# Centring the query and key weights on ScalarE and the value weights on VectorE, with the first sequence turned in two banks

## The diff under test

ScalarE now takes all three weight means before the two bias scalings, then centres the query and the key weights in two instructions. VectorE centres the value weights alone, in one instruction placed behind the second sequence's statistics. The first sequence's two transposes write to `bank_t` and `bank_o[0]`. ScalarE copies out the first half, and VectorE the second, between the second sequence's means and the third sequence's statistics. The projection of the first sequence waits for both.

```diff
-            for n in range(2):
+            for n in range(3):
                 nc.scalar.activation(w_means[:, n], w_raw[:, n], ACT.Copy, scale=-1.0 / D,
                                      accum_out=w_neg_mean[:, n:n + 1]).then_inc(w_mean_ready, 1)
             ...
-            nc.scalar.activation(w_means[:, 2], w_raw[:, 2], ACT.Copy, scale=-1.0 / D,
-                                 accum_out=w_neg_mean[:, 2:3]).then_inc(w_mean_ready, 1)
-            act.wait_ge(w_mean_ready, 3)
-            nc.scalar.activation(w_cen[:, 2, 0:D], w_raw[:, 2], ACT.Identity, bias=w_neg_mean[:, 2:3]).then_inc(w_v_centred, 1)
+            act.wait_ge(w_mean_ready, 2)
+            for n in range(2):
+                nc.scalar.activation(w_cen[:, n, 0:D], w_raw[:, n], ACT.Identity, bias=w_neg_mean[:, n:n + 1]).then_inc(w_qk_centred, 1)
 ...
             def xnT_out(b, u):
+                if b == 0:
+                    act.wait_ge(first_tile_ps, 1)
+                    nc.scalar.activation(xnT[:, 0, 0:P], bank_t[:, 0:P], ACT.Copy).then_inc(xnT_ready, 1)
+                    return
 ...
             def centre_weights():
                 dve.wait_ge(wqkv_loaded, 16)
-                dve.wait_ge(w_mean_ready, 2)
-                nc.vector.tensor_tensor(w_cen[:, 0:2, 0:D], w_raw[:, 0:2], w_neg_mean[:, 0:2].unsqueeze(2).to_broadcast([P, 2, D]),
-                                        ALU.add).then_inc(w_qk_centred, 1)
+                dve.wait_ge(w_mean_ready, 3)
+                nc.vector.tensor_scalar(w_cen[:, 2, 0:D], w_raw[:, 2], w_neg_mean[:, 2:3], None, ALU.add).then_inc(w_v_centred, 1)
             def prologue():
 ...
+                stats1(1, 1)
                 centre_weights()
-                stats1(1, 1)
                 normalise1(0, 0)
                 dve.wait_ge(st1_done, 2)
                 means1(1, 1)
+                dve.wait_ge(xnT_ps, 1)
+                nc.vector.tensor_copy(xnT[:, 0, P:S], bank_o[0][:, 0:P]).then_inc(second_half_ready, 1)
                 stats1(2, 0)
 ...
-                pe.wait_ge(w_qk_centred, 1)
+                pe.wait_ge(w_qk_centred, 2)
 ...
             def transpose_xn(b, u):
+                if b == 0:
+                    pe.wait_ge(first_tile_ready, 1)
+                    nc.tensor.transpose(bank_t[:, 0:P], xn[:, 0, 0], ident[:]).then_inc(first_tile_ps, 1)
+                    pe.wait_ge(xn_ready, 1)
+                    nc.tensor.transpose(bank_o[0][:, 0:P], xn[:, 0, 1], ident[:]).then_inc(xnT_ps, 1)
+                    return
 ...
             def project(b, u):
                 pe.wait_ge(*xnT_of(b))
                 if b == 0:
                     pe.wait_ge(wqk_ready, 1)
+                    pe.wait_ge(second_half_ready, 1)
```

More of the change, by code:

```diff
@@ L210, in sandwich_block @@
         first_tile_ready = sem("first_tile_ready")
+        first_tile_ps = sem("first_tile_ps")
+        second_half_ready = sem("second_half_ready")
         blocks_ready = sem("blocks_ready")
@@ L551, in xnT_out @@
                     return
+                if b == 0:
+                    act.wait_ge(first_tile_ps, 1)
+                    nc.scalar.activation(xnT[:, 0, 0:P], bank_t[:, 0:P], ACT.Copy).then_inc(xnT_ready, 1)
+                    return
                 act.wait_ge(xnT_ps, b + 1)
-                if not isinstance(b, int) or b >= 2:
+                if b >= 2:
                     act.wait_ge(s_ps, b - 1)
@@ L1085, in transpose_xn @@
                     return
[L1086 to L1089, removed]
+                if b == 0:
                     pe.wait_ge(first_tile_ready, 1)
+                    nc.tensor.transpose(bank_t[:, 0:P], xn[:, 0, 0], ident[:]).then_inc(first_tile_ps, 1)
+                    pe.wait_ge(xn_ready, 1)
+                    nc.tensor.transpose(bank_o[0][:, 0:P], xn[:, 0, 1], ident[:]).then_inc(xnT_ps, 1)
+                    return
+                pe.wait_ge(xn_ready, b + 1)
+                pe.wait_ge(xnT_ready, b)
                 for j in range(J):
-                    if b == 0 and j == 1:
-                        pe.wait_ge(xn_ready, 1)
                     last = nc.tensor.transpose(bank_t[:, j * P:(j + 1) * P], xn[:, u, j], ident[:])
@@ L1101, in project @@
                 pe.wait_ge(*xnT_of(b))
-                if isinstance(b, int) and b == 0:
+                if b == 0:
                     pe.wait_ge(wqk_ready, 1)
+                    pe.wait_ge(second_half_ready, 1)
                 nc.tensor.matmul(bank_q[:, 0:S], wqk_bias[:, 0:D], xnT[:, u], start=True, stop=True).then_inc(qw_ps, 1)
```

## The program it belongs to

```python
x = x + _layernorm(_L0_attn_ref(_layernorm(x), Wq, bq, Wk, bk, Wv, bv))
x = x + _layernorm(_L0_ffn_ref(_layernorm(x), w_gate, w_up, w_down))
# attention: softmax(Q K^T / sqrt(128)) V, with Q, K, V = x W^T + b
# feed-forward: (silu(x w_gate^T) * (x w_up^T)) w_down^T, int32 weights times 1/127
```

## Where the time went without the edit

| quantity | value |
|---|---|
| median of 3 runs | 111.92 us (111.84 to 111.97) |
| the profiled execution's own time | 111.74 us |
| its span in the profile | 109.9 us |
| TensorE matmul busy | 103.5 us (94%) |
| VectorE busy | 89.7 us (82%) |
| ScalarE busy | 84.6 us (77%) |
| GpSimd busy | 56.8 us (52%) |
| granted TensorE clock | 9 tenths or more in each of the 40 slices |

### Profiler output for the unedited kernel

How to read it: one execution, slowest core, us unless ns; L and a number is a source line. 1 busy time by engine, 2 the same in 40 slices (tenths; PEclk the granted TensorE clock), 3 DMA queues, 4 the chain that set the end, 5 groups by cost and what they waited for, 6 DMA issues and landing times.

```text
span 109.9 us, 2453 instructions
## 1 busy us (share of the span) xinstructions
PE 103.5 (94%) x689; PEld 93.4 (85%) x689; DVE 89.7 (82%) x289; ACT 84.6 (77%) x321; POOL 56.8 (52%) x125
## 2 busy tenths in 40 slices
PE   6889999999999999999999999999999999999950
PEld 6868799999999999999997769999999999988940
DVE  0588997689989899999989989999999993736271
ACT  5533769899999999998989999877676767676540
POOL 4265456675867778544326108782424242424680
PEclk9999999999999999999999999999999999999999
DMA  1899600306733050300000034323535353202053
GB/s 54 244 341 380 246 3 7 88 11 87 271 12 92 1 95 4 70 25 3 6 0 0 0 118 158 98 108 95 191 98 194 101 191 95 96 5 91 15 173 111
DMA packets 10991, 10.93 MB, mean 99 GB/s; under 512 B 1505, under 2 KB 9057, under 8 KB 10977
## 3 DMA queue, kind: packets, MB, share of 16 engines
q1 hardware_dynamic: 10688, 10.50, 31.7%
q10 hardware_dynamic: 288, 0.26, 0.7%
HBM read 7.08 MB, written 3.68 MB: 98 GB/s over the span
## 4 chain that ended last, share of the span: by engine, by line
PE 79%; DVE 7%; POOL 3%; DMA 3%; ACT 3%; issue 1%; SPq 1%; POOLq 0%
PE bank_o L1148 11%; PE bank_p L1203 9%; PE bank_o L1203 7%; PE bank_q L1105 7%; PE bank_k L1124 6%; PE bank_v L1111 6%; PE bank_s L1124 6%; PE bank_p L1137 6%; PE bank_q L1185 5%; PE bank_k L1185 5%; PE bank_v L1185 5%; PE bank_s L1185 4%; DMA x_sb<-in_L_attn_x 3%; POOL rs_y L480 2%; DVE xn L894 2%; PE bank_t L1094 2%
## 5 line engine op out<-in xcount | busy, mean ns | idle before, releaser
L462 POOL TENSOR_TENSOR rstd_all<-var_all,minus_half 128x4 f32<-128x4 f32 (+1 forms) x24 | 22.6, 942 | 7.7 <-ACT square_o L534 3.9
L1148 PE MATMUL bank_o<-cv,pT 128*128 128x129 f32 x128 | 17.9, 282 | 0.0
L1148 PEld LDWEIGHTS bank_o<-cv,pT 128*128 128x128 f32 x128 | 15.5, 191 | 0.7 <-ACT pT L572 0.7
L545 ACT ACTIVATE square_x<-x_sb,neg_mean 128x128 f32<-128x128 f32 x32 | 12.6, 402 | 0.5 <-DVE x_sb L852 0.5
L1203 PEld LDWEIGHTS bank_o<-wdT,hid 128*128 128x128 f32 x96 | 11.8, 192 | 0.6
L572 ACT ACTIVATE pT<-bank_p 128x512 f32<-128x512 f32 x16 | 9.6, 597 | 3.1 <-PE bank_p L1137 3.0
L1203 PE MATMUL bank_o<-wdT,hid 128*128 128x128 f32 x96 | 11.8, 275 | 0.0
L483 POOL TENSOR_TENSOR y_out<-y_out,x_sb 128x256 f32<-128x256 f32 x6 | 4.4, 729 | 13.8 <-ACT y_out L615 13.8
L1203 PEld LDWEIGHTS bank_p<-wdT,hid 128*128 128x128 f32 x84 | 10.5, 191 | 0.6
L923 DVE SCALAR_TENSOR_TENSOR hid<-silu_g,bank_s 128x512 f32<-128x512 f32 x12 | 8.1, 678 | 3.3 <-ACT silu_g L624 3.2
L923 DVE SCALAR_TENSOR_TENSOR hid<-silu_g,bank_k 128x512 f32<-128x512 f32 x12 | 8.2, 684 | 3.1 <-ACT silu_g L624 3.1
(11 more groups left out here) (131 smaller groups left out, 277.4 us busy)
## 6 DMA issues: line engine op xcount, KB each, us to landing
x_sb<-in_L_attn_x SPq DMA_DIRECT2D x3, 512.0 KB, 6.5
xn_rows<-xn_blocks SPq DMA_DIRECT2D x6, 256.0 KB, 2.0
xn2T_all<-xn_rows SPq DMA_DIRECT2D x6, 256.0 KB, 2.7
out_x<-y_out SPq DMA_DIRECT2D x6, 256.0 KB, 2.1
rstd_bc<-rstd_rows SPq DMA_DIRECT2D x5, 256.0 KB, 3.8
xT_sb<-in_L_attn_xT SPq DMA_DIRECT2D x2, 512.0 KB, 6.6
wguT_int<-in_L_ffn_w_gate_upT SPq DMA_DIRECT2D x1, 384.0 KB, 7.8
out_x<-y_out SPq DMA_DIRECT2D x3, 128.0 KB, 2.0
```

Of the source, the lines that this page charges most:

```text
L462: nc.gpsimd.tensor_tensor(rstd, var, minus_half[:, 0:var.shape[1]], ALU.pow).then_inc(rstd_ready, 1)
L545: last = nc.scalar.activation(square_x[:, u, j:j + 1], x1_sb[:, t, :], ACT.Square, bias=neg_mean[:, t], accum_out=ssq_x[:, u, j:j + 1])
L1148: last = nc.tensor.matmul(bank_o[u][:, j * (D + 1):(j + 1) * (D + 1)], pT[:, u, t, j * P:(j + 1) * P], cv[:, u, t, 1:D + 2], start=(t == 0 ...
```

## Measured

About level: a run takes 0.23% more time than it did.

The changed kernel took 112.25 us (median of 19 executions, 111.92 to 113.83) against 111.91 us (111.67 to 112.22, also 19) for the kernel before. The ratio is 1.0023 with a 95% interval of 1.0012 to 1.0034, so the change costs 0.26 us (0.13 to 0.38). Four of the 19 took 113.6 us or more; the ratio leaves them out, and so do the medians further down that are said to be without executions above 113 us. The other 15 have a median of 112.13 us. The profiled execution took 111.92 us with a span of 110.1 us, against 111.74 and 109.9 before. The granted clock of the head's stretches was 1.00 in both traces.

A forecast was written before the change was run, and what follows sets the result against it. It took TensorE to bound the kernel (79% of the chain of waits); later transposes, less the split copy's gain, and VectorE's late value-weight copy summed to 0.43 us lost, giving 112.3 us, 8 times in 10 between 111.9 and 112.6.

The forecast's parts named there:

- VectorE's program order: VectorE in the head: copy of the second half waits for the second transpose; statistics, means and value-weight copy come only then.
- A loss in the head reaches the end.: Whole kernel: behind the head it is matmul after matmul until the seam, so a microsecond lost there reaches the end.
- The query and key weights are centred near 5.65 us, and the product is 0.5 later.: ScalarE in the head: centring done at about 5.65 us, before 5.12; query-key product about 0.5 later.
- VectorE's value centring moves the first normalisation to about 5.95, and the transposes end 0.25 later.: VectorE in the head: centring of some 0.25 us moves normalisation from 5.73 to about 5.95; transposes end some 0.25 later.
- The split copy gives back 0.1 to 0.2 us.: Behind the transposes: half a sequence copied per engine, instead of a whole on ScalarE (0.38), gives back 0.1 to 0.2 us.
- The first projection starts 0 to 0.1 us later.: TensorE in the head: first projection into `bank_q` starts 0 to 0.1 us later than before, a near tie.
- how the kernel could be faster: Head: `bank_q` some 0.1 us sooner, value copy still arriving under it; about 111.8 us; faster by over 0.2%: chance 0.12.
- Statistics, means and value copy take 0.92 us behind VectorE's copy.: VectorE, behind its half copy ending near 7.2: third sequence's statistics, means and value-weight copy take 0.92 us, as before.
- The value weights are copied by 8.12 us and `bank_v` begins near 8.16, 0.43 us late.: Head: value-weight copy ends near 8.12 us; products into `bank_v` begin near 8.16, before 7.73; 0.43 us lost on TensorE.

## Looking back

### Why the prediction was right, and where its steps missed

The main cause is VectorE's program order, and the prediction named it. VectorE's copy of the second half of the first sequence waits for the second transpose. Behind it, in order, stood the third sequence's statistics and means and then the copy of the value weights. That copy ended at 7.77 us instead of 7.32, TensorE's first value product waited for it, and the stretch from the first projection to the first scores grew from 1.81 to 2.13 us. With the split copy alone, and the weights centred as before, the stretch was also 2.13 us and the kernel took 112.19 us for 111.83. With the value-weight copy moved ahead of those statistics, the rest of the change kept, the stretch was 1.78 us and the loss was gone: 111.83 us for 111.83, without executions above 113 us. The measured ratio of the change is 1.0023 (1.0012 to 1.0034), or 0.26 us; the prediction was 112.3 us, or some 0.4 us.

The Trainium skill, page "Trainium Architecture — The Big Picture", section "What this means for kernel authors", says that the engines are independent processors and that work on one doesn't block another unless a semaphore stands between them. The trace agrees, and shows the price of adding one: the new wait on the second transpose left VectorE idle for 0.30 us ahead of its copy, and all that stood behind the copy on VectorE moved with it.

Point by point:

- "A loss in the head reaches the end." Right. The scores were 0.20 us later in the trace of the change, and the last operation on VectorE 0.19 us later (107.50 for 107.31). The seam and the second phase took nothing off it.
- "The query and key weights are centred near 5.65 us, and the product is 0.5 later." Right: 5.59 us (4.91 + 0.68), and the product at 5.74 for 5.27.
- "VectorE's value centring moves the first normalisation to about 5.95, and the transposes end 0.25 later." Wrong. The normalisation began at 5.57 us instead of 5.73, and the second transpose ended at 6.59 for 6.71. Part of this is luck with the data: the second sequence had landed by 4.82 us in this trace and at 5.20 in that of before. The statistics and the 0.27 us centring were done by 5.49, and GpSimd's power, which the normalisation also needs, ended at 5.53. The rest is a term that was too large. In the whole change with one more warm-up matmul, where the data landed later (by 5.12), the normalisation began 0.59 us behind the start of those statistics (5.12 to 5.71), for 0.50 before (5.23 to 5.73). By these traces, as an estimate, the centring would have cost 0.09 us with data as late as before, and not 0.22.
- "The split copy gives back 0.1 to 0.2 us." Wrong: it gave nothing. From the end of the second transpose to the start of `bank_q` it was 0.48 us before (6.71 to 7.19) and 0.48 after (6.59 to 7.07), and 0.47 or 0.48 in the four other traces with the split copy. The copy itself was shorter, 0.29 for 0.38 us, but `bank_q` started 0.15 us behind it (6.92 to 7.07), where it had started 0.04 to 0.06 us behind ScalarE's copy.
- "The first projection starts 0 to 0.1 us later." It started 0.12 us earlier, because the transposes were that much earlier. (0.25 late less 0.1 to 0.2 given back is 0.05 to 0.15, too, and not 0 to 0.1.) The prediction had said how the kernel could be faster: an early start of `bank_q`, and a value-weight copy that still arrives under it. The first half came true. The second did not: the copy ended at 7.77 us, and TensorE stood still for it.
- "Statistics, means and value copy take 0.92 us behind VectorE's copy." Right: 6.84 to 7.77 us, 0.93. They began while the copy was still recorded as running (to 6.92), so they ended 0.85 us behind it.
- "The value weights are copied by 8.12 us and `bank_v` begins near 8.16, 0.43 us late." Mis-sized. The copy ended at 7.77 us: 0.28 us of the difference is VectorE's half copy, which ended at 6.92 and not near 7.2, and 0.07 the overlap just told. The product began at 7.83 us for 7.73. Its weight loads, which before ran from 7.51 us under the projection, now began only at 7.82, so it also took longer (0.71 for 0.61) and ended at 8.54 for 8.34. The loss in the trace is 0.20 us: the stretch is 0.32 longer, and the earlier start of `bank_q` gives back 0.12. The 0.43 held a late transpose that didn't come.

That the forecast is so near to 112.25 us is in part luck. This median counts the four executions above 113 us; the other 15 have a median of 112.13, which is 0.22 us above the kernel before. The ratio gives 0.26, the two profiled executions 0.18 (111.92 for 111.74). All of this is about half of the 0.43 in the prediction's sum. When the first data land and how fast the head's matmuls run vary by some tenths between executions. The 0.12 us that `bank_q` was early in one trace is within that: in the other kernels with the late query-key product it began at 7.10, 7.17, 7.18 and 7.30 us, and at 7.81 in the one profiled at 113.6 us. The stretch from `bank_q` to the scores is the steadier figure: 2.13, 2.13 and 2.14 us in the three kernels with the split copy ahead of the statistics and the value-weight copy behind them, and 1.78 to 1.81 us in four others, the kernel before among them (the one profiled at 113.6 us is left out).

What the later query-key product costs by itself isn't settled below 0.2 us. It isn't free of effect: in the changed kernel the chain of waits in the head runs through it. But from the start of the normalisation to the end of the second transpose it was 0.98 us before and 0.98 to 1.06 in the four traces with the split copy and the head's matmuls fast (1.02 in the change), so it took 0.08 us there at most. With the split copy taken out and one more warm-up matmul this stretch was 1.37 us (5.46 to 6.83), as the query-key product took 0.70 us there. Even so that kernel's ratio to the kernel before is 1.0002 (0.9983 to 1.0021).

### What to carry to other kernels

Before a copy is split between two engines, look at what stands behind it on the second engine. A wait put ahead of other work delays all of that work, and here it delayed a copy on which TensorE depended by 0.45 us, to save 0.09 us of copying. Where such a split is wanted, put the next operand that TensorE needs directly behind it and the statistics after that. Here this took the loss away, and gained nothing over the single copy. To compare two traces whose first data landed at different times, measure a stretch between two events on the critical engine, not the absolute time of one.

### What the runs showed of the hardware that was not expected

A handoff isn't the same length each time. In the kernel before, TensorE's matmul began 0.04 us after ScalarE's one copy of the first sequence (7.15 to 7.19 in the chain of waits), and in the changed kernel 0.04 to 0.06 us after VectorE's copy of the value weights (7.77 to 7.83). But it began 0.15 us after VectorE's half copy (6.92 to 7.07), after ScalarE's centred weights (5.59 to 5.74) and, in the kernel before, after the weights that VectorE centred (5.12 to 5.27). The profile doesn't say why. It isn't the engine that hands over, as both engines stand on both sides. Nor is it only that TensorE has more than one semaphore to wait for, as it had two ahead of the first of these matmuls as well. What is left wasn't tested.

TensorE's matmuls have two speeds in the head, and the granted clock reads 1.00 for both. Ahead of the head's first product TensorE runs nine warm-up matmuls on a dummy tile. This is the timeline of a kernel with the weights centred as in the change and the split copy left out, in an execution of 113.6 us:

```profile
3.13 2.13 PE L1057 MATMUL bank_p<-warm_tile 128*128 128x128 f32 x9
...
5.82 0.77 PE L1062 MATMUL bank_s<-w_cen 128*128 128x129 f32 x2 [0.56 <-ACT w_cen L522]
...
7.81 1.22 PE L1106 MATMUL bank_q<-xnT,wqk_bias 128*128 128x256 f32 x2
```

The product into `bank_s` took 0.77 us there and 0.46 in the changed kernel, that into `bank_q` 1.22 and 0.67. The warm-up matmuls ended at 5.26 us, none of them faster than 421 ns (in the changed kernel some took 274), and TensorE then stood idle for 0.56 us. The matmuls stayed slow up to the row biases, which ended at 10.61 us; the transposes behind them took 0.38 us, as in the changed kernel. From `bank_q` to the scores this execution took 3.01 us (7.81 to 10.82), 1.20 more than the kernel before. In the kernel with the split copy alone the warm-up matmuls were as slow and also ended at 5.26, but the product followed at once, and its `bank_q` took 0.67 us.

The Trainium skill, page "TensorE: Matmul & The Clock Gate", section "What's actually happening", says that the throttled state, 1.2 GHz, is the default, that activity releases the clock to 2.4 GHz, and that the moment varies between executions. The durations fit two such levels, 1.22 us against 0.67 for the same product. The granted clock of 1.00 over the same stretches doesn't show them, so in these traces the speed has to be read from the duration of a matmul.

With nine warm-up matmuls, 4 of 19 executions of the change, 6 of 12 with the split copy left out, 2 of 12 with the value weights copied first and 1 of 12 of the split copy alone took 113.2 us or more; with ten, none of 36 took more than 112.8. The kernel before, whose query-key product comes 0.47 us earlier, had 1 above 113 in 77. The two such executions of kernels with the early product read a mean granted clock of 0.976 and 0.977, the twelve of kernels with the late product 1.00, so they need not have the same cause. An idle gap behind slow warm-up matmuls fits the twelve. It isn't shown, since only one such execution was traced, and it plays no part in the ratio of 1.0023.
